# Table look-ups by one-hot products in a DLRM tower: seven features for two batch tiles at once in float32r, all feature evictions on ScalarE

## The chip, the core and the metric

One core of a Trainium2 chip runs the whole program. The metric is device time in microseconds (us). The kernel before takes 440.86 us, the median of three runs (440.52 to 442.08). The execution that was profiled took 439.46 us, and its span, from the first to the last instruction, is 437.6 us.

## What is computed

```python
e = stack([tbl_i[ids[:, i]] for i in range(26)])      # 2048 x 26 x 128, float32
sd = einsum('bfd,bd->bf', e, dense)                   # 26 dots with the dense row
ss = einsum('bfd,bgd->bfg', e, e)                     # all pairs of features
z = concat([dense, sd, upper triangle of ss])         # 128 + 26 + 325
h = relu(concat([z, dense]) @ W_top1 + b_top1)        # 607 -> 512
h = relu(h @ W_top2 + b_top2)                         # 512 -> 256
y = h @ W_top3                                        # 256 -> 1
```

Feature f of the kernel is row `ids[:, f - 1]` of `tbl_(f-1)`; feature 0 is the dense row. The tables have 1000, 1250, 12500 or 125000 rows of 128 float32 values.

## The kernel before

The batch of 2048 is 16 tiles of 128 rows, and two buffers (u = 0, 1) take turns. A tile has five stages.

- **Cold features** (20, in `COLD_GROUPS`, five groups of four) are gathered from HBM: one `indirect_dma_start` on GpSimd (L314) per feature and tile, so 20 per tile, into `rows[u]`. Gathering for tile t + 2 starts when DVE has copied its ids (`stage_rows`, L366), which waits for the last transposes of tile t. TensorE transposes each group (`transposes`, L645) into one of two PSUM banks `tp`.
- **Hot features** (6, in `HOT_GROUPS`, tables of 1000 rows) are looked up by products (`onehot_products`, L634). At the start each table is split into three bf16 parts (ACT L515, DVE L436 and L440). Per tile DVE compares the float16 ids with the row numbers (`make_onehot`, L383, 16 instructions of 125x384 in bf16). A feature is then 8 chunks of 125 rows by 3 parts, 24 products of 128 columns. They are made one tile ahead, between the gram of one tile and the transposes of the next.
- **Eviction**: DVE empties bank 0 of `tp`, ACT empties bank 1, into `feats[u]` (L344, L515).
- **Gram** (`gram_half`, L664): four halves of 8 float32 matmuls into two PSUM buffers `gp`. For each, DVE and ACT both copy half of it into `dots[u]` (L335, L515). SP packs `dots` into `z` by 11 DMAs per tile (L267).
- **The layers** of tile t - 2 run between the transposes (layer 1, L674 and L676) and the halves of the gram (layers 2 and 3, L686 and L699).

The order on each engine is the program's order, and the middle tiles are a hardware loop over pairs of tiles. ACT converts the ids of a later tile to float16 (`convert_ids`, 125x768) behind the dense copy of each tile. For the last tile SP issues 7 of the 11 packing DMAs and GpSimd 4.

Of the kernel before, what the change touches and what calls it, by code (L numbers as in the profile page):

```python
# [7 lines left out]
P = 128  # L8


HOT_GROUPS = ((22, 23, 25), (9, 15, 18))
COLD_GROUPS = ((1, 2, 3, 4), (5, 6, 7, 8), (10, 11, 12, 13), (14, 19, 20, 21), (16, 17, 24, 26))
K = 125


def build(nc, io):
    fp32, i32, bf16, fp16 = mybir.dt.float32, mybir.dt.int32, mybir.dt.bfloat16, mybir.dt.float16
# [16 lines left out]

    rows_of = {f: io[f"tbl_{f - 1}"].shape[0] for group in HOT_GROUPS for f in group}
    chunks_of = {f: -(-n // K) for f, n in rows_of.items()}
    assert all(n % K == 0 and n <= 1250 for n in rows_of.values())
    hot = [f for group in HOT_GROUPS for f in group]
    cold = [f for group in COLD_GROUPS for f in group]
    assert sorted(hot + cold) == list(range(1, NF))  # L40
    HOT, NH, NC = len(hot), len(HOT_GROUPS), len(COLD_GROUPS)

    CH = min(chunks_of.values())
    CHMAX = max(chunks_of.values())
    ends_of = [max(chunks_of[f] for f in group) for group in HOT_GROUPS]

# [7 lines left out]
    def long_ones(g):  # L54
        return [s for s, f in enumerate(HOT_GROUPS[g]) if chunks_of[f] > CH]

    def onehot_at(g, s, c):

        if c < CH:
            return (c * len(HOT_GROUPS[g]) + s) * P  # L60
        extra = long_ones(g)
        return (CH * len(HOT_GROUPS[g]) + (c - CH) * len(extra) + extra.index(s)) * P

    def onehot_columns(g):
        return (CH * len(HOT_GROUPS[g]) + (ends_of[g] - CH) * len(long_ones(g))) * P

    EACH = NC + NH  # L70

    def bank_and_turn(u, k, t, kind, i):

        if kind == "cold":
            special = {0: (0, 1, 3, 5, 6)[i], 1: EACH + NH + i, TILES - 1: NH + EACH * (TILES - 1) + i}
            c = EACH * u + NH + NH + i
        else:
            special = {0: (2, 4)[i], 1: EACH + i, 2: EACH + NH + NC + i}
            c = EACH * u - EACH + NH + i
        if isinstance(t, int) and t in special:  # L80
            return special[t] % 2, special[t] // 2
        return c % 2, EACH * k + c // 2

    def of_tile(t, u, k):

        return 1 - u, k + u, t + 1
# [18 lines left out]
    LAYER1_AFTER = (0, 1, 2, 3)  # L105
    LAYER1_AFTER_LAST = (0, 1, 2, 2)
    BY_POOL = 4
# [15 lines left out]
    with ctx:  # L123
# [3 lines left out]
        def sem(name):  # L127
# [11 lines left out]
        hot_ids = [sb(f"hot_ids{u}", [P, HOT * P], i32) for u in range(2)]  # L139
        hot_ids16 = [sb(f"hot_ids16_{u}", [K, HOT * P], fp16) for u in range(2)]  # L140
        onehot = [sb(f"onehot{g}", [K, onehot_columns(g)], bf16) for g in range(NH)]
        feats = [sb(f"feats{u}", [P, P * PAD]) for u in range(2)]
        dots = [sb(f"dots{u}", [P, (NF - 1) * P]) for u in range(2)]
        z = [sb(f"z{u}", [P, ZC * P]) for u in range(2)]
        w1a = sb("w1a", [P, N1])
        w1b = sb("w1b", [P, N1])
# [22 lines left out]
        split = [sem(f"split{i}") for i in range(3)]  # L169
        split_rest = sem("split_rest")  # L170
# [8 lines left out]
        hot_ids_loaded = [sem(f"hot_ids_loaded{u}") for u in range(2)]  # L179
# [5 lines left out]
        onehot_ready = [sem(f"onehot_ready{g}") for g in range(NH)]  # L185
# [5 lines left out]
        packed_by_pool = sem("packed_by_pool")  # L191
# [14 lines left out]
            (w1a[:, :], w1[0:D, :]),  # L206
            (w1b[:, :], w1[D + PAIRS:, :]),
# [15 lines left out]

        block = ctx.enter_context(nc.Block())

        def over_tiles(eng, tile, first=None, between=None):

            (first or tile)(0, 0, 0)
            tile(1, 0, 1)
            if between:  # L230
                between()
            with eng.Fori(1, TILES // 2 - 1) as k:
                tile(0, k, 2 * k)
                tile(1, k, 2 * k + 1)
            tile(0, TILES // 2 - 1, TILES - 2)
            tile(1, TILES // 2 - 1, TILES - 1)
# [8 lines left out]

        staged, room = [], [(d, (NF - 1) * P) for d in dots] + [(stage, CHMAX * D)]
        for f in hot:
# [13 lines left out]
        def load_hot_ids(eng, u, t):  # L261
            eng.dma_start(hot_ids[u][:, :], io["hot_ids"][bass.ds(t, 1), :].partition_broadcast(P)) \
               .then_inc(hot_ids_loaded[u], 16)

        def pack_piece(eng, u, piece, done):
            f, width, g, n, c, row = piece
            eng.dma_start(z[u][row:row + n * width, c * P:(c + 1) * P], dots[u][g:g + n, f * P:(f + width) * P]) \  # L267
               .then_inc(done, 16)

        @block.sync  # L270
        def _(sp):
# [4 lines left out]
            for u in range(2):  # L276
                load_hot_ids(sp, u, u)
# [11 lines left out]
            with nc.allow_non_contiguous_dma(reason="biases and W_top3: a few words per partition, once"):  # L289
                for dst, src in weight_loads:  # L290
                    sp.dma_start(dst, src).then_inc(weights_loaded, 16)

            def pack(u, k, t):
# [3 lines left out]
                for piece in pieces if there(t + 1) else pieces[:-BY_POOL]:  # L297
# [528 lines left out]
```

## Time and profile before

| | |
|---|---|
| median of three runs | 440.86 us |
| the profiled execution, its span | 439.46 us, 437.6 us |
| TensorE busy | 87% of the span |
| GpSimd busy (only gathers), without the time between gathers | 71% |
| VectorE busy | 52% |
| ScalarE busy | 41% |
| from the last gather's end to the last instruction | 28.7 us |

TensorE is the busiest by the page, but GpSimd also needs 0.30 us between any two gathers that counts as idle. So the two have to be compared by the time that a tile takes on each, not by the busy share.

### The profile page before, as it was taken

The numbers are of one execution on the slowest core, as the hardware profiler recorded it, in microseconds if no ns is written. First come the engines' busy times: TensorE is split into PE (matmuls) and PEld (weight loads), VectorE is DVE, ScalarE is ACT, GpSimd is POOL, SyncE is SP. The second block draws the span as 40 slices with busy tenths as digits, with TensorE's granted clock in tenths as the row PEclk, the third lists the DMA queues.
The fourth block names the chain that finished last, engine by engine and source line by source line (L and its number), as shares of the span: only waits on it lengthen the run. The fifth ranks groups of instructions, "written<-read, shape, count | busy, mean of one in ns | idle before, by whom it ended". The sixth has DMA issues, their size and how long they took to land.

```text
span 437.6 us, 11157 instructions
## 1 busy us (share of the span) xinstructions
PE 378.8 (87%) x4450; PEld 372.6 (85%) x4450; DVE 229.6 (52%) x572; ACT 178.5 (41%) x322; POOL 311.1 (71%) x331
## 2 busy tenths in 40 slices
PE   0076889989989898989899898989899898988597
PEld 0065888989989898989899898989899898988596
DVE  5566534765463727465564727374655636344052
ACT  3453341444353444344452534354443434346051
POOL 5877777777777777777777777777777777777210
PEclk9998899999999999999999999999999999999889
DMA  7994221323323232323223142323223231222100
GB/s 191 284 275 102 76 72 51 93 67 81 80 53 108 53 101 56 101 59 91 66 54 106 49 107 53 98 59 98 62 73 84 54 106 49 71 57 66 31 10 10
DMA packets 29510, 36.74 MB, mean 84 GB/s; under 512 B 8983, under 2 KB 21589, under 8 KB 29364
## 3 DMA queue, kind: packets, MB, share of 16 engines
q0 software_dynamic: 10368, 21.03, 18.4%
q1 hardware_dynamic: 17108, 9.95, 9.2%
q10 hardware_dynamic: 2016, 5.51, 4.0%
q8 instruction: 13, 0.21, 0.2%
q14 instruction: 5, 0.04, 0.0%
HBM read 33.37 MB, written 0.01 MB: 76 GB/s over the span
## 4 chain that ended last, share of the span: by engine, by line
PE 40%; POOL 38%; issue 16%; DMA 2%; DVE 2%; ACT 0%; POOLq 0%; DVEq 0%
POOL rows L314 38%; PE tp L634 16%; PE gp L664 12%; PE h1p L676 4%; PE tp L645 3%; DMA rows<-in_tbl,idx 2%; PE h2p L686 2%; PE h1p L674 1%; DVE feats L344 1%; PE gp L785 1%; DVE onehot L383 0%; ACT feats L515 0%; DVE w1z L390 0%; PE gp L776 0%; PE h1p L686 0%
## 5 line engine op out<-in xcount | busy, mean ns | idle before, releaser
L314 POOL DMA_INDIRECT rows<-in_tbl,idx x320 | 308.0, 963 | 99.3 <-issue 96.0
L664 PE MATMUL gp<-feats 128*123 128x104 f32 x1024 | 122.9, 278 | 21.2 <-ACT feats L515 8.6
L634 PE MATMUL tp<-onehot,table_part 125*128 125x128 bf16 x2304 | 135.0, 222 | 7.0 <-issue 6.1
L634 PEld LDWEIGHTS tp<-onehot,table_part 125*128 125x128 bf16 x2304 | 133.6, 100 | 7.8 <-issue 7.8
L664 PEld LDWEIGHTS gp<-feats 128*123 128x123 f32 x1024 | 118.0, 194 | 24.3 <-issue 24.3
L515 ACT ACTIVATE dots<-gp 27x208 f32<-27x208 f32 x128 | 79.3, 620 | 86.9 <-PE gp L664 86.2
L515 ACT ACTIVATE feats<-tp 128x256 f32<-128x256 f32 (+2 forms) x87 | 56.5, 722 | 141.8 <-PE tp L634 75.1
L344 DVE COPY feats<-tp 128x256 f32<-128x256 f32 (+2 forms) x89 | 54.8, 671 | 113.2 <-PE tp L634 69.5
L335 DVE COPY dots<-gp 27x208 f32<-27x208 f32 x128 | 77.3, 604 | 62.1 <-PE gp L664 61.2
L645 PE MATMUL tp<-ident,rows 128*128 128x128 f32 x320 | 49.3, 277 | 26.4 <-DMA rows<-in_tbl,idx 24.3
L383 DVE TENSOR_SCALAR onehot<-hot_ids,row_of 125x384 bf16<-125x384 f16 x256 | 66.0, 321 | 4.7 <-ACT hot_ids L515 4.7
L645 PEld LDWEIGHTS tp<-ident,rows 128*128 128x128 f32 x320 | 37.0, 143 | 28.0 <-issue 19.0
L676 PE MATMUL h1p<-z,w1z 126*128 126x128 f32 x360 | 50.0, 274 | 0.0
L676 PEld LDWEIGHTS h1p<-z,w1z 126*128 126x128 f32 x360 | 45.0, 191 | 0.0
L686 PE MATMUL h2p<-h,w 128*128 128x128 f32 x248 | 30.8, 277 | 1.6 <-ACT h L533 1.2
L686 PEld LDWEIGHTS h2p<-h,w 128*128 128x128 f32 x248 | 29.0, 192 | 1.8 <-ACT h L533 1.4
L674 PE MATMUL h1p<-dense,w1d 128*128 (+1 forms) x120 | 23.2, 275 | 0.0
L533 ACT ACTIVATE h<-h1p,b 128x128 f32<-128x128 f32 x60 | 16.9, 369 | 3.1 <-PE h1p L676 3.1
L674 PEld LDWEIGHTS h1p<-dense,w1d 128*128 128x128 f32 x120 | 18.1, 191 | 0.0
L515 ACT ACTIVATE table_part<-dots 125x1024 bf16<-125x1024 f32 x12 | 12.1, 1050 | 12.5 <-DMA dots<-in_tbl 12.1
L408 DVE TENSOR_SCALAR h<-h2p,b 128x128 f32<-128x128 f32 x30 | 9.1, 347 | 12.3 <-PE h2p L686 12.2
L515 ACT ACTIVATE hot_ids<-hot_ids 125x768 f16<-125x768 int32 x16 | 13.6, 853 | 0.0
(35 smaller groups left out, 65.1 us busy)
## 6 DMA issues: line engine op xcount, KB each, us to landing
hot_ids<-in_hot_ids ACTq DMA_DIRECT2D x14, 384.0 KB
rows<-in_tbl,idx POOLq DMA_INDIRECT x320
dots<-in_tbl SPq DMA_DIRECT2D x6, 448.0 KB
dense<-in_dense_by_tile SPq DMA_DIRECT2D x1, 1024.0 KB, 12.7
hot_ids<-in_hot_ids SPq DMA_DIRECT2D x2, 384.0 KB
z<-dots SPq DMA_DIRECT2D x16, 39.0 KB
w<-in_W_top SPq DMA_DIRECT2D x1, 512.0 KB
z<-dots SPq DMA_DIRECT2D x16, 30.0 KB
```

The source lines that it names most:

```text
L314: pool.indirect_dma_start(rows[u][:, row_at[f] * D:(row_at[f] + 1) * D], None, io[f"tbl_{f - 1}"][:, :], bass.IndirectOffsetOnAxis(idx[u][ ...
L335: last = copy(dst[0:NF, h * HALF:(h + 1) * HALF, :, j], src[j * PAD:j * PAD + NF, :, j * (NF - 1):(j + 1) * (NF - 1)])
L344: last = copy(dst[:, f:f + (n - 1) * step + 1:step, :], src[:, at:at + n, :])
L383: made = dve.tensor_scalar(onehot[g][:, to:to + n * P], hot_ids16[u][:, at + lo * P:at + (lo + n) * P], row_of32[0:K, c:c + 1], None, ALU. ...
L515: return act.activation(dst, src, ACT.Copy)
L533: act.activation(h1[:, c * P:(c + 1) * P], h1p[:, c * P:(c + 1) * P], ACT.Relu, bias=b1[:, c:c + 1]).then_inc(h1_relu, 1)
L634: last = pe.matmul(tp[b][:, s * P:(s + 1) * P], part[:, rows_at:rows_at + D], onehot[g][:, hots:hots + P], start=c == 0 and i == 0, stop=c ...
L645: last = pe.transpose(tp[b][:, m * P:(m + 1) * P], rows[u][:, row_at[f] * D:(row_at[f] + 1) * D], ident[:, :])
L664: last = pe.matmul(gp[h % 2][0:P - PAD + NF, c * P:c * P + PER * (NF - 1)], feats[u][:, b * PAD:(b + PER - 1) * PAD + NF], batch[:, b:b + ...
L674: pe.matmul(out, w1d[:, c * P:(c + 1) * P], dense[:, bass.ds(t * P, P)], start=True, stop=False)
L676: last = pe.matmul(out, w1z[0:zrows[q], q * N1 + c * P:q * N1 + (c + 1) * P], z[u][0:zrows[q], q * P:(q + 1) * P], start=False, stop=q == ...
L686: last = pe.matmul(out, w2[:, q * N2 + c * P:q * N2 + (c + 1) * P], h1[:, q * P:(q + 1) * P], start=q == 0, stop=q == C1 - 1)
```

## The change

It does these things together:

1. The products take **seven** features, in pairs (`HOT_PAIRS`), for **two tiles at once**: the moving operand is 256 columns, the table is in **two float32r parts** (was three of bf16), and the one-hot tiles are float32r. Feature 24 has a table of 1250 rows, so 10 chunks. Per pair of tiles that is (6 x 8 + 10) x 2 = 116 products.
2. **19** features are gathered per tile; the last group has three.
3. **ACT evicts all** of `tp`, both banks; DVE none.
4. DVE makes the one-hot tiles of two tiles at once: 24 instructions of 125x512 and 10 of 125x256 per pair, those of the first two `HOT_PAIRS` between the grams of the pair's tiles, the others at the start of the next pair.
5. ACT converts the ids for two tiles in one instruction (125x1792), behind the gram of the first tile. SP loads these ids, no longer ACT.
6. `dots` is one tensor, the second tile of a pair at partition 32; the tables are staged in `rows[1]`, `w1ab`, `dots` and `stage`, and the rows of `W_top1` for the dense features are loaded last.
7. The last tile's packing is split over SP, ACT and GpSimd (4, 4 and 3 DMAs).

The diff, cut to the tables, the one-hot tiles and the order on DVE (`next_ids_and_tiles`), the order of a pair on ACT (`pair`), the products on TensorE and the last packing:

```diff
-HOT_GROUPS = ((22, 23, 25), (9, 15, 18))
-COLD_GROUPS = ((1, 2, 3, 4), (5, 6, 7, 8), (10, 11, 12, 13), (14, 19, 20, 21), (16, 17, 24, 26))
+HOT_PAIRS = ((9, 15), (18, 22), (23, 25), (24,))
+COLD_GROUPS = ((1, 2, 3, 4), (5, 6, 7, 8), (10, 11, 12, 13), (14, 19, 20, 21), (16, 17, 26))
...
-        parts = [sb(f"table_part{i}", [K, TABLE], bf16) for i in range(3)]
+        parts = [sb(f"table_part{i}", [K, TABLE], fp32r) for i in range(2)]
...
+                for c in range(chunks[i]):
+                    made = dve.tensor_scalar(onehot[v][:, c * wide[i]:(c + 1) * wide[i]],
+                                             hot_ids16[:, at:at + wide[i]], row_of32[0:K, c:c + 1], None,
+                                             ALU.is_equal)
+            def next_ids_and_tiles(k):
+                next_rows(0, k)
+                copy_grams(0, 2 * k)
+                if there(2 * k + 2):
+                    for i in range(2):
+                        make_onehot(k + 1, i)
+                next_rows(1, k)
+                copy_grams(1, 2 * k + 1)
...
+            def pair(k):
+                for u in range(2):
+                    t = 2 * k + u
...
+                    place_dense(u, t)
+                    for i in range(NC):
+                        if u == 0 and i < NH:
+                            empty_hot(k, i)
...
+                        empty_cold(k, u, i)
+                    if there(t - 2) and there(t + 1):
+                        relu1(t - 2)
+                    copy_grams(u, t)
+                    if u == 0 and there(t + 2):
+                        convert_ids(k + 1)
...
+                for m, f in enumerate(HOT_PAIRS[i]):
...
+                    for c in range(chunks[i]):
+                        rows_at, hots = table_at[f] + c * D, c * wide[i] + m * 2 * P
+                        for n, part in enumerate(parts):
+                            last = pe.matmul(tp[b][:, m * 2 * P:(m + 1) * 2 * P], part[:, rows_at:rows_at + D],
+                                             onehot[v][:, hots:hots + 2 * P], start=c == 0 and n == 0,
+                                             stop=c == chunks[i] - 1 and n == 1)
...
+        def pack_last(eng, queue):
+            eng.wait_ge(gram_copied_dve, HALVES * TILES + 2)
+            eng.wait_ge(gram_copied_act, HALVES * TILES + 2)
+            for piece in last_pieces[queue]:
+                pack_piece(eng, 1, piece, (packed_by_pool if queue == "pool" else last_packed)[piece[4]])
```

ScalarE (ACT) in the loop, second tile of a pair, before: `128x2x128` and `128x128` are evictions of a hot group, the `128x4x128` ones of cold groups.

```order
L515 ACTIVATE feats<-tp 128x2x128
L515 ACTIVATE feats<-tp 128x128
L515 ISA
L515 ACTIVATE feats<-dense 128x128
L515 ACTIVATE hot_ids_1<-hot_ids 125x768
L351 REGISTER_ALU
L515 ACTIVATE feats<-tp 128x4x128
```

The same place of the changed kernel, from the last gram copies of the pair's first tile on:

```order
L477 ACTIVATE dots<-gp 27x8x26 x2
L481 ISA
L485 ISA
L477 ACTIVATE hot_ids<-hot_ids 125x1792
L477 ISA
L477 ACTIVATE feats<-dense 128x128
L477 ACTIVATE feats<-tp 128x4x128
L492 REGISTER_ALU
L477 ACTIVATE feats<-tp 128x4x128 x2
```

The conversion, now of 1792 columns, stands ahead of all five evictions of the pair's second tile, and no hot group lies between the gram and these transposes any more.

VectorE (DVE) in the changed kernel, between the gram copies of the first and of the second tile of a pair:

```order
L342 COPY dots<-gp 27x8x26 x2
L364 REGISTER_ALU
L368 REGISTER_ALU
L370 TENSOR_SCALAR onehot<-hot_ids,row_of 125x512 x8
L368 REGISTER_ALU
L370 TENSOR_SCALAR onehot<-hot_ids,row_of 125x512 x8
L406 REGISTER_ALU
L357 ISA
L357 COPY idx<-ids_all 128x26
L412 ISA
L342 COPY dots<-gp 27x8x26 x2
```

Sixteen one-hot instructions in one piece now stand ahead of the id copy that lets GpSimd go on and of the next gram copies; before, they stood in shares of 3 to 6 between evictions:

```order
L383 TENSOR_SCALAR onehot<-hot_ids_1,row_of 125x384 x5
L351 REGISTER_ALU
L344 COPY feats<-tp 128x2x128 x2
L383 TENSOR_SCALAR onehot<-hot_ids_1,row_of 125x384 x4
L366 ISA
L366 COPY idx<-ids_all 128x26
L383 TENSOR_SCALAR onehot<-hot_ids_1,row_of 125x384 x4
```

## Rows read from the trace of the kernel before

**Rows 1.** The page: busy time and share of each engine.

```profile
PE 378.8 (87%) x4450; PEld 372.6 (85%) x4450; DVE 229.6 (52%) x572; ACT 178.5 (41%) x322; POOL 311.1 (71%) x331
```

**Rows 2.** Busy time in eight consecutive tiles: stretch, engines, clock, DMA; sum below.

```profile
155.30:179.70 24.40, 22.97 (x283) 22.76 (x281) 12.88 (x34) 10.79 (x20) 18.61 (x20) 1.00 0.28 78
...
sum 194.26, PE 183.31 PEld 181.65 DVE 108.68 ACT 82.46 POOL 147.09; mean PE 22.91 PEld 22.71 DVE 13.58 ACT 10.31 POOL 18.39
```

**Rows 3.** Groups by line and form: count, busy us, mean ns, idle before.

```profile
L314 POOL DMA_INDIRECT rows<-in_tbl,idx x320 | 308.0, 963 | 99.3 <-issue 96.0 <-DVE idx L366 3.3
L515 ACT ACTIVATE dots<-gp 27x208 f32<-27x208 f32 x128 | 79.3, 620 | 86.9 <-PE gp L664 86.2
L383 DVE TENSOR_SCALAR onehot<-hot_ids,row_of 125x384 bf16<-125x384 f16 x256 | 66.0, 321 | 4.7 <-ACT hot_ids L515 4.7
L515 ACT ACTIVATE feats<-tp 128x512 f32<-128x512 f32 x25 | 27.0, 1079 | 31.5 <-PE tp L645 20.1 <-issue 11.1
L515 ACT ACTIVATE hot_ids<-hot_ids 125x768 f16<-125x768 int32 x16 | 13.6, 853 | 0.0
```

**Rows 4.** Timeline of one middle tile: start, length, engine, instructions, idle before.

```profile
203.73 8.20 PE L634 MATMUL tp<-onehot,table_part 125*128 125x128 bf16 x144
211.77 0.61 PE L645 MATMUL tp<-ident,rows 128*128 128x128 f32 x4
212.22 0.39 PE L674 MATMUL h1p<-dense,w1d 128*128 x2
...
213.11 0.60 PE L645 MATMUL tp<-ident,rows 128*128 128x128 f32 x4
...
219.14 1.94 PE L664 MATMUL gp<-feats 128*123 128x104 f32 x16 [1.43 <-ACT feats L515]
220.91 1.97 PE L686 MATMUL h2p<-h,w 128*128 128x128 f32 x16
```

**Rows 5.** Timeline: gathers beside DVE instructions with SBUF operands.

```profile
11.28 1.20 DVE L436 TENSOR_TENSOR dots<-dots,table_part 125x1024 f32<-125x1024 f32 x1
11.58 1.72 POOL L314 DMA_INDIRECT rows<-in_tbl,idx  x1 [0.30 <-issue]
...
92.36 1.53 DVE L383 TENSOR_SCALAR onehot<-hot_ids,row_of 125x384 bf16<-125x384 f16 x6 [0.24 <-ACT hot_ids L515]
93.43 1.05 POOL L314 DMA_INDIRECT rows<-in_tbl,idx  x1 [0.30 <-issue]
```

**Rows 6.** Timeline of the start.

```profile
1.20 0.89 SPq L262 DMA_DIRECT2D hot_ids<-in_hot_ids  x2
3.65 1.17 POOL L314 DMA_INDIRECT rows<-in_tbl,idx  x1 [2.08 <-DVE idx L366]
5.26 1.28 ACT L515 ACT_TABLE_LOAD   x1 [5.26 <-DMA hot_ids<-in_hot_ids]
28.77 24.27 SPq L291 DMA_DIRECT2D w1z<-in_W_top  x32
45.47 8.73 PE L664 MATMUL gp<-feats 128*123 128x104 f32 x64 [2.25 <-issue]
82.34 8.20 PE L634 MATMUL tp<-onehot,table_part 125*128 125x128 bf16 x144
```

**Rows 7.** Timeline of the end.

```profile
397.99 0.60 PE L645 MATMUL tp<-ident,rows 128*128 128x128 f32 x4
407.95 0.94 POOL L314 DMA_INDIRECT rows<-in_tbl,idx  x1 [0.30 <-issue]
410.50 0.66 PE L645 MATMUL tp<-ident,rows 128*128 128x128 f32 x4 [3.44 <-DMA rows<-in_tbl,idx]
412.43 10.09 PE L664 MATMUL gp<-feats 128*123 128x104 f32 x64 [1.27 <-issue]
426.15 1.14 ACT L533 ACTIVATE h<-h1p,b 128x128 f32<-128x128 f32 x4 [2.34 <-PE h1p L676]
434.95 0.52 PEld L705 LDWEIGHTS h2p<-w,h 128*128 128x128 f32 x4 [0.64 <-DVE h L503]
```

More of the change, by code:

```diff
@@ L30, in build @@
     assert TILES % 2 == 0 and TILES >= 6 and D == P
-    rows_of = {f: io[f"tbl_{f - 1}"].shape[0] for group in HOT_GROUPS for f in group}
+    hot = [f for pair in HOT_PAIRS for f in pair]
+    cold = [f for group in COLD_GROUPS for f in group]
+    assert sorted(hot + cold) == list(range(1, NF))
+    rows_of = {f: io[f"tbl_{f - 1}"].shape[0] for f in hot}
     chunks_of = {f: -(-n // K) for f, n in rows_of.items()}
     assert all(n % K == 0 and n <= 1250 for n in rows_of.values())
[L38 to L43, printed above, removed]
+    HOT, NH, NC = len(hot), len(HOT_PAIRS), len(COLD_GROUPS)
     CHMAX = max(chunks_of.values())
-    ends_of = [max(chunks_of[f] for f in group) for group in HOT_GROUPS]
+    chunks = [chunks_of[pair[0]] for pair in HOT_PAIRS]
+    wide = [2 * P * len(pair) for pair in HOT_PAIRS]
+    assert all(chunks_of[f] == chunks[i] for i, pair in enumerate(HOT_PAIRS) for f in pair)
     table_at, columns = {}, 0
@@ L52, in build, with bank_and_turn, slot_and_turn @@
     row_at = {f: i for i, f in enumerate(cold)}
[L54 to L86, printed above, removed]
+    BATCHES = []
+    for i in range(NC):
+        if i < NH:
+            BATCHES.append(("hot", i))
+        BATCHES.append((0, i))
+    BATCHES += [(1, i) for i in range(NC)]
+    EACH = len(BATCHES) // 2
+    assert len(BATCHES) % 2 == 0
+    def bank_and_turn(k, kind, i):
+        n = BATCHES.index((kind, i))
+        return n % 2, EACH * k + n // 2
+    def slot_and_turn(k, i):
+        return i % 2, NH // 2 * k + i // 2
+    assert NH % 2 == 0
     pieces, c, row = [], 0, 0
@@ L222, in build, with over_pairs @@
                                          w1[first:first + g0 + n - g, :]))
+        weight_loads += [(w1ab[:, 0:N1], w1[0:D, :]), (w1ab[:, N1:], w1[D + PAIRS:, :])]
         block = ctx.enter_context(nc.Block())
-        def over_tiles(eng, tile, first=None, between=None):
-            (first or tile)(0, 0, 0)
-            tile(1, 0, 1)
+        def over_pairs(eng, pair, first=None, between=None):
+            (first or pair)(0)
             if between:
@@ L232, in over_tiles @@
             with eng.Fori(1, TILES // 2 - 1) as k:
[L233 to L236, printed above, removed]
+                pair(k)
+            pair(TILES // 2 - 1)
         def there(t):
@@ L243, in table_of @@
             return tensor[:, table_at[hot[s]]:table_at[hot[s]] + chunks_of[hot[s]] * D]
-        staged, room = [], [(d, (NF - 1) * P) for d in dots] + [(stage, CHMAX * D)]
-        for f in hot:
+        staged = [rows[1][0:K, s * CHMAX * D:s * CHMAX * D + chunks_of[hot[s]] * D] for s in range(2)]
+        room = [(w1ab, 2 * N1), (dots, (NF - 1) * P), (stage, CHMAX * D)]
+        for f in hot[2:]:
             n = chunks_of[f] * D
@@ L391, in _ @@
             dve.wait_ge(first_ids_loaded, 16)
-            for u in range(2):
-                stage_rows(u, u)
+            stage_rows(0, 0)
             for u in range(2):
@@ L495, in _, with pair @@
+            def pair(k):
+                for i in range(2, NH):
+                    make_onehot(k, i)
+                next_ids_and_tiles(k)
+            over_pairs(dve, pair, pair0)
             relu2(TILES - 2)
@@ new lines, in pair @@
+            def pair(k):
+                for u in range(2):
+                    t = 2 * k + u
+                    behind = there(t - 2)
+                    for i in range(NC):
+                        if u == 0 and i < NH:
+                            onehot_products(k, i)
+                        if i == NC - 2 and not there(t + 1):
+                            layer2(t - 2)
+                        transposes(k, u, i)
+                        if i == 0 and behind:
+                            layer1_wait(u, k - 1)
+                        for c in range(C1):
+                            if behind and (LAYER1_AFTER if there(t + 1) else LAYER1_AFTER_LAST)[c] == i:
+                                last = layer1_chunk(u, t - 2, c, h1p[:, c * P:(c + 1) * P])
+                                if c == C1 - 1:
+                                    last.then_inc(h1_ready, 1)
+                    gram_wait(u, k, t)
+                    for h in range(HALVES):
+                        gram_half(u, t, h)
+                        if behind and there(t + 1):
+                            if h == 0:
+                                layer2(t - 2)
+                            if h == 2:
+                                layer3(t - 2)
```

373 lines of the change are left out of this document (127 added, 246 removed).

## The prediction

> **What bounds the kernel now.** I read the busy shares first [rows 1]: TensorE 87%, GpSimd 71%. They mislead, so the second view is the busy time by tile [rows 2]. Eight tiles take 194.26 us, 24.28 each, of which TensorE is busy 22.91, at a granted clock of 1.00. The reader is to see that TensorE is nearly full and neither DVE (13.6) nor ACT (10.3) is. The third is the groups by form [rows 3]: the 320 gathers are busy 308.0 us, with 99.3 us between them, of which only 3.3 waits for ids. So GpSimd runs from its first gather to its last. One takes 0.94 us [rows 7] and 0.30 more, about 1.25: 20 take 25.0 us, a little more than TensorE's 24.28. TensorE starts its steady pace late (its tile 2 begins at 82.34, rows of the start [rows 6]) and catches up with the gathers only at the end, where it waits 3.44 us for the last rows [rows 7]. Both limits end nearly together, and a change has to move both.
>
> The timeline of a tile [rows 4] splits TensorE's time: products 8.04 (203.73 to 211.77), five groups of transposes at 0.45, four of layer 1 at 0.89, four gram halves at 1.77, layer 2 at 1.8, and a stall of 1.43 ahead of the gram, where it waits for ACT's last eviction.
>
> **The change, part by part, per pair of tiles.**
>
> *Gathers.* 19 for 20: 304 x 1.248 = 379.4 us in all, 20 us less.
>
> *Products.* Before, 288 in 2 x 8.04 = 16.1 us, 56 ns each. After, 116 of 256 columns. No row has a float32r product. From below: the bf16 rate, 2 x 56 = 112 ns. From above: float32 transposes take 0.45/4 = 111 ns for 128 columns [rows 4], so 222 ns for 256. Between them decides what those 111 ns are. Four float32 products of one moving column still follow each other by (0.52 - 0.19)/3 = 110 ns by their weight loads [rows 7], so 110 ns is what loading 128 float32 columns takes, and says nothing of the moving side. A load of 110 ns hides under 256 columns at the bf16 rate. I take 111 ns: 12.9 us, 3.2 less. The page "TensorE: Matmul & The Clock Gate" of the Trainium skill, section Back-to-back issue gap, has 262 cycles for 256 columns, an estimate of 109 ns; with it the pair would be 0.2 us shorter.
>
> *Transposes.* Two fewer: 0.2 less.
>
> *Evictions and conversion.* ACT takes all groups (1.08 for 512 columns [rows 3], about 0.8 for the last group of three). A group of transposes and a part of layer 1 last 1.34, so ACT keeps up, and the first tile of a pair stalls 1.4 as now. Not so the second. From the end of the first tile's gram, ACT needs 0.2 to see it, 1.26 for the last copies (2 x 0.62, [rows 3]), the conversion of 1792 columns (0.85 for 768, so 1.0 ns a column and 1.85), 0.43 for the dense copy and 1.08 for the first eviction: 4.8. TensorE has only two banks and is through with two groups after 2.7, so its third group waits until 5.1: a stall of 2.5. Then ACT goes on at 1.08 and ends its fifth eviction at 9.0; with 0.3 until TensorE sees it the gram starts at 9.35, for 5.65 of work: 3.7 of stall in place of 1.4. Behind the conversion are queued all evictions of that tile, and DVE's one-hot tiles. Before, the products (8.04) lay between gram and transposes and hid the conversion.
>
> *One-hot tiles on DVE.* Now DVE makes 16 per tile of 384 columns in bf16, in shares that hold nobody up; six in a row take 1.53 [rows 5], 0.24 each without the last one's tail. No row has a float32r output. From below 0.24 us for one; from above the rate of the float32 subtraction of the tables (1.20 for 1024 columns [rows 5], 1.04 ns a column, 0.15 fixed): 0.69 for 512. The present rate fits four columns a cycle of 1.04 ns (0.10 + 0.14), so half of that, 0.41, lies between. I take 0.41, as only the output has widened: 6.5 us for the sixteen. They run from 3.3 to 9.8 us after the gram's end and the next gram copy is due at 11.3, so nothing waits. The page "VectorE: DVE Perf Modes" of the Trainium skill, section Mode 2x_2P, lets a one-source instruction between SBUF operands run at two a cycle in float32; it gives the same as my choice.
>
> *DVE against GpSimd.* Gathers last longer only beside DVE work of this kind [rows 5]: 1.72 beside a table subtraction, 1.05 beside one-hot tiles. From 60 us on the trace has 17 gathers of over 0.97 us (the first at 68.78, the last at 360.46), 16 of them beside one-hot tiles, and 2.2 us in all. If a longer instruction hits more often and for longer, wide ones (0.27 of streaming for 0.10) may cost 6 to 14 us in all. Then the last gather ends at 3.65 + 379.4 + 2.5 (table stage) + 2 to 14 = 388 to 400, and the gram, 13.6 us behind it as now (408.9 to 422.5 [rows 7]), at 401 to 413. TensorE's own chain ends its gram at 413 (below), so this is hidden, just. The page "SBUF — State Buffer" of the Trainium skill, section Who interferes with whom, says that a two-port DVE instruction shuts GpSimd out for its whole length; the stretches by 0.1 agree, and it speaks for the upper end.
>
> *Start.* SP issues the same loads and two more table pieces; the weights (24.27 for the first-layer rows [rows 6]) end near 54, two more by 57, and only then come the ids of pair 1. These took 4.1 at the start (1.20 to 5.26 [rows 6]), so they land at 61. ACT converts until 62.9, evicts until 68.4; the second gram runs from 68.8 at the pace of the first one, 8.73 [rows 6], until 77.5; its copies, `w1d` and the way back take 2.3. Pair 1 starts at 79.8, for 82.3.
>
> *End.* Packing over three queues: SP's 7 DMAs at 0.8 become 4, but TensorE was busy meanwhile with layers 1 and 2. ACT's four DMAs (0.6 each by GpSimd's) now stand ahead of its relu (426.15 [rows 7]), due 1.5 us after them. Between 0.3 less and 0.9 more; I take +0.4.
>
> **The sum.** A pair: 48.56 - 3.2 - 0.2 + 2.3 (second tile) + 0.2 (shorter cover for the hot eviction of one feature) = 47.7. Six pairs from 79.8 end at 366.0. In the last pair the first tile takes 12.9 + 2.1 + 3.6 + 7.1 + 1.9 + 1.4 = 29.0, to 395.0. The second took 14.44 before its gram (397.99 to 412.43 [rows 7]), less the 3.44 for the rows, plus 0.9 for evictions by one engine: 11.9. Its gram is 7.1 without the slow clock after that wait (10.09 now). It ends at 414. Then 15.1 as now (422.5 to 437.6) and 0.4: a span of 429.5, an execution of 431.4 (1.86 more, as now), and by the ratio of median to profiled run (440.86/439.46) **433 us**. A difference of 0.5%, 2.2 us, is about what the measurement tells from none.
>
> **Rivals.**
>
> *One-hot tiles at the float32 rate* (the other side). At 0.69 the sixteen take 11.0, from 3.3 to 14.3 after the gram's end. Copy, relu, copy (1.2, 1.3, 1.2) and the way back bring the fourth half of the second gram to 18.6, where TensorE would be there at 16.5: 2.1 per pair, plus 2 at the start: 7 x 2.1 + 2 = 17, **450 us**. It decides from about 0.56 us for 512 columns. For it: the output is 4 bytes; against it: only one operand is read.
>
> *The clock drops in the 2.5 us stall.* After waits of 3.4 the gram took 10.09 for 7.1. Stalls of 1.43 leave the clock at 1.00 [rows 2]; 2.5 lies between. At 1.7 per pair: **445 us**.
>
> *Float32r at 222 ns.* 12.9 more per pair, seven pairs: **523 us**. For it: all 4-byte instructions here take 110. Against it: the weight load explains that.
>
> *The stall behind the conversion is hidden.* Then the gathers bound: last gram at 402, **421 us**. For it: the evictions could overlap better than my bank arithmetic; against it: ACT's order is fixed.
>
> **Chances.** Forecast 0.57, one-hot rate 0.13, clock 0.12, float32r 0.08, hidden stall 0.10. Faster: forecast and hidden stall, and a little of the clock case less a little of the forecast's upper edge: 0.66. Within 0.5% (438.7 to 443.1): 0.12. Slower 0.22. The range goes from the gather bound to the one-hot case, 421 to 449; the forecast's own is 425 to 439.
>
> **What would show it.** A product every 0.11 us; one-hot tiles of 512 near 0.41; a pair of 47.7 us with TensorE waiting for ACT's feats some 2.5 us in the second tile, right behind the conversion; GpSimd waiting for ids or ending well before the last gram; no wait for rows at the end; pair 1 near 80. I am wrong if a product takes over 0.12, if the gram waits for DVE copies, or if the clock is below 1.00 in the loop.

## The result and the profile after

Median after **450.31 us** (449.62 to 452.05, 4 runs), before 440.69 (439.91 to 442.08, 4 runs) beside it: ratio 1.0221, 95% interval 1.0181 to 1.0260. Forecast were 433 and "faster"; the time lies just above the range. It meets the number of a rival, 450 for slow one-hot tiles, but by chance: what that rival says did not happen (a one-hot instruction takes 0.40 us, below). The profiled execution has a span of 447.8 us, where the sum of the prediction had 429.5. Some executions of a kernel are slower than the rest, at a lower granted clock: the intervals of ratios, here and below, leave them out, the medians hold all, and the profiles of four kernels below (ids on 128 partitions, reordered, early conversion, long wait) are of such slow executions.

The page's busy line of the changed kernel, against [rows 1]:

```profile
PE 368.3 (82%) x3058; PEld 357.7 (80%) x3058; DVE 214.7 (48%) x494; ACT 226.8 (51%) x398; POOL 326.0 (73%) x314
```

TensorE has 10.5 us less to do, as meant. GpSimd has 14.9 more, though 16 gathers are gone. The chain of work that ended last, as shares of the span, before and after:

```profile
PE 40%; POOL 38%; issue 16%; DMA 2%; DVE 2%; ACT 0%; POOLq 0%; DVEq 0%
POOL 70%; issue 23%; PE 4%; DMA 1%; ACTq 1%; ACT 1%; DVE 0%; POOLq 0%
```

After the change it runs through the gathers and the gaps between them ("issue") nearly from end to end. One pair in the middle, against the tiles of [rows 2] (stretch, engines, clock, DMA):

```profile
185.00:232.20 47.20, 44.18 (x385) 43.22 (x384) 25.39 (x60) 27.19 (x49) 36.54 (x36) 1.00 0.28 76
```

A pair takes 47.2 us, 1.4 less than two tiles before (48.56), and 47.7 was forecast. TensorE is idle for 3.0 us of it. The first such pair takes 48.7 (clock 0.72 in its first 6 us) and one late pair 53.8, by a wait for rows (below); the other four take 47.2 to 47.3. So TensorE's own pace is not where the 18 us went. The groups, against [rows 3] (count, busy us, mean ns, idle before):

```profile
L320 POOL DMA_INDIRECT rows<-in_tbl,idx x304 | 323.5, 1064 | 94.6 <-issue 91.4 <-DVE idx L357 3.1
L580 PE MATMUL tp<-onehot,table_part 125*128 125x256 f32 x928 | 123.3, 292 | 27.4 <-DVE table_part L422 20.5 <-DVE onehot L370 2.6 <-DVE w1d L449 2.3
L370 DVE TENSOR_SCALAR onehot<-hot_ids,row_of 125x512 fp32r<-125x512 f16 x192 | 77.9, 481 | 55.8 <-ACT hot_ids L477 34.5 <-PE tp L580 21.3
L477 ACT ACTIVATE hot_ids<-hot_ids 125x1792 f16<-125x1792 int32 x8 | 13.8, 1731 | 11.4 <-DMA hot_ids<-in_hot_ids 11.3
```

The first row is one loss: a gather lasts 1064 ns in the mean, for 963. The end of the last row is the other: 11.3 us of waiting for ids. Both in the timeline. The start, against [rows 6], with the size of an ids' load before and after:

```profile
hot_ids<-in_hot_ids SPq DMA_DIRECT2D x2, 384.0 KB
hot_ids<-in_hot_ids SPq DMA_DIRECT2D x8, 875.0 KB
12.81 1.28 ACT L477 ACT_TABLE_LOAD   x1 [12.81 <-DMA hot_ids<-in_hot_ids]
58.34 0.62 SPq L250 DMA_DIRECT2D hot_ids<-in_hot_ids  x1
69.48 1.70 ACT L477 ACTIVATE hot_ids<-hot_ids 125x1792 f16<-125x1792 int32 x1 [11.34 <-DMA hot_ids<-in_hot_ids]
76.99 9.78 PE L610 MATMUL gp<-feats 128*123 128x104 f32 x64 [1.08 <-issue]
89.07 2.23 PE L580 MATMUL tp<-onehot,table_part 125*128 125x256 f32 x10 [2.30 <-DVE w1d L449]
```

The ids of pair 0 are there at 12.8 (5.3 before). Those of pair 1 are issued at 58.3 and land at 69.5, and pair 1 starts at 89.07: 9.3 later than forecast and 6.7 later than the same place before. Then the middle of a pair, against [rows 4, 5]:

```profile
217.82 6.42 DVE L370 TENSOR_SCALAR onehot<-hot_ids,row_of 125x512 fp32r<-125x512 f16 x16 [1.64 <-ACT hot_ids L477]
219.22 0.63 PE L591 MATMUL tp<-ident,rows 128*128 128x128 f32 x4 [1.66 <-ACT feats L477]
219.52 1.28 POOL L320 DMA_INDIRECT rows<-in_tbl,idx  x1 [0.30 <-issue]
221.10 3.29 POOL L320 DMA_INDIRECT rows<-in_tbl,idx  x1 [0.30 <-issue]
223.34 1.94 PE L610 MATMUL gp<-feats 128*123 128x104 f32 x16 [0.80 <-ACT feats L477]
...
232.22 4.04 PE L580 MATMUL tp<-onehot,table_part 125*128 125x256 f32 x32
236.10 0.60 PE L591 MATMUL tp<-ident,rows 128*128 128x128 f32 x4
```

The gather at 221.10 lasts 3.29 us and ends at 224.39, just behind the one-hot batch (224.24). One like it, of 2.5 to 4.9 us, stands in each batch between a pair's grams. Of 304 gathers some 70 touch a one-hot batch; together they last 33.6 us longer than 0.945 each (before: 84, and 2.1). The last rows of the kernel, against [rows 7]:

```profile
321.63 0.90 PE L591 MATMUL tp<-ident,rows 128*128 128x128 f32 x3 [5.65 <-DMA rows<-in_tbl,idx]
...
333.29 4.04 PE L580 MATMUL tp<-onehot,table_part 125*128 125x256 f32 x32
354.06 1.94 PE L610 MATMUL gp<-feats 128*123 128x104 f32 x16 [0.32 <-ACT feats L477]
380.58 4.04 PE L580 MATMUL tp<-onehot,table_part 125*128 125x256 f32 x32
...
418.64 0.94 POOL L320 DMA_INDIRECT rows<-in_tbl,idx  x1 [0.30 <-issue]
421.31 0.55 PE L591 MATMUL tp<-ident,rows 128*128 128x128 f32 x3 [1.83 <-DMA rows<-in_tbl,idx]
422.92 8.74 PE L610 MATMUL gp<-feats 128*123 128x104 f32 x64 [1.06 <-issue]
```

The last gather ends at 419.58 (forecast 388 to 400), and TensorE waits for rows four times, 8.1 us in all, from 315 on. Behind such waits the clock is lower: 0.81 from 315 to 333, and the last gram takes 8.74 us for 7.1.

The account against the forecast, along TensorE: pair 1 +9.3; the last gram's end 431.66 for 414, so +8.4 more behind that start, by the waits for rows and the slow stretches behind them; the tail 16.1 for 15.5, +0.6. That is the 18.3. Along GpSimd: all gathers together last 9.7 us longer than 0.945 each before 60 us, where the forecast had 2.5, and 26.2 behind it, where it had 2 to 14.

### The profile page after: what moved, and what is told of

The parts are those of the page before. It is cut to its first block, busy times and chain, and to the rows that moved or that the text cites. A ratio compares the mean times of both kernels' runs of the same rounds, so it can differ in the third digit from the quotient of the medians.

```text
span 447.8 us, 8299 instructions
## 1 busy us (share of the span) xinstructions
PE 368.3 (82%) x3058; PEld 357.7 (80%) x3058; DVE 214.7 (48%) x494; ACT 226.8 (51%) x398; POOL 326.0 (73%) x314
## 4 chain that ended last, share of the span: by engine, by line
POOL 70%; issue 23%; PE 4%; DMA 1%; ACTq 1%; ACT 1%; DVE 0%; POOLq 0%
POOL rows L320 70%; PE gp L610 2%; ACTq L255 1%; PE h2p L632 1%; DMA rows<-in_tbl,idx 1%; DMA ids_all<-in_ids 0%; PE gp L713 0%; ACT dots L477 0%; ACT h L508 0%; PE h1p L632 0%; PE h2p L651 0%; POOLq L220 0%; PE tp L591 0%; DVE h L465 0%; DVE h L461 0%
## 5 line engine op out<-in xcount | busy, mean ns | idle before, releaser
L320 POOL DMA_INDIRECT rows<-in_tbl,idx x304 | 323.5, 1064 | 94.6 <-issue 91.4
L477 ACT ACTIVATE feats<-tp 128x256 f32<-128x256 f32 (+2 forms) x176 | 103.7, 727 | 96.3 <-PE tp L580 81.1
L580 PE MATMUL tp<-onehot,table_part 125*128 125x256 f32 x928 | 123.3, 292 | 27.4 <-DVE table_part L422 20.5
L580 PEld LDWEIGHTS tp<-onehot,table_part 125*128 125x128 f32 x928 | 117.0, 196 | 29.1 <-issue 25.4
L370 DVE TENSOR_SCALAR onehot<-hot_ids,row_of 125x512 fp32r<-125x512 f16 (+1 forms) x272 | 102.1, 450 | 69.8 <-ACT hot_ids L477 34.5
L591 PEld LDWEIGHTS tp<-ident,rows 128*128 128x128 f32 x304 | 35.3, 145 | 43.5 <-issue 31.8
L357 DVE COPY idx<-ids_all 128x26 int32 (+1 forms) x16 | 3.0, 190 | 55.0 <-PE tp L591 54.8
L477 ACT ACTIVATE hot_ids<-hot_ids 125x1792 f16<-125x1792 int32 x8 | 13.8, 1731 | 11.4 <-DMA hot_ids<-in_hot_ids 11.3
L255 POOL DMA_DIRECT2D z<-dots x3 | 1.8, 609 | 14.1 <-ACT dots L477 14.1
```

The lines of the kernel that those rows point to most:

```text
L320: pool.indirect_dma_start(rows[u][:, row_at[f] * D:(row_at[f] + 1) * D], None, io[f"tbl_{f - 1}"][:, :], bass.IndirectOffsetOnAxis(idx[u][ ...
L370: made = dve.tensor_scalar(onehot[v][:, c * wide[i]:(c + 1) * wide[i]], hot_ids16[:, at:at + wide[i]], row_of32[0:K, c:c + 1], None, ALU.i ...
L477: return act.activation(dst, src, ACT.Copy)
L580: last = pe.matmul(tp[b][:, m * 2 * P:(m + 1) * 2 * P], part[:, rows_at:rows_at + D], onehot[v][:, hots:hots + 2 * P], start=c == 0 and n ...
L591: last = pe.transpose(tp[b][:, m * P:(m + 1) * P], rows[u][:, row_at[f] * D:(row_at[f] + 1) * D], ident[:, :])
```

## The experiments

**Theory A**, formed from these rows: two limits of their own, TensorE's late start by the ids' load, and GpSimd slowed by the one-hot batches. **Theory B**: one of them carries all, or neither does. Each section below sharpens both for its kernel. Each kernel's ratio is to runs of before beside it (medians 439.16 to 441.93 us). "Longest" is the longest gather behind 100 us.

| kernel | median us (runs) | ratio to before, 95% | pair 1 starts | last gather ends | longest |
|---|---|---|---|---|---|
| changed kernel | 450.31 (4) | 1.022 [1.018, 1.026] | 89.07 | 419.6 | 4.87 |
| ids on 128 partitions | 442.91 (10) | 1.005 [1.000, 1.010] | 79.50 | 416.1 | 4.87 |
| few one-hots | 440.47 (11) | 1.001 [0.998, 1.005] | 92.92 | 400.5 | 1.21 |
| both | 427.08 (4) | 0.970 [0.962, 0.978] | 76.72 | 392.8 | 1.19 |
| one-hots spread | 441.19 (10) | 1.005 [1.000, 1.010] | 84.58 | 412.2 | 3.09 |
| 128-column products | 443.8 (1) | | 88.70 | 415.3 | 3.65 |
| 256-wide one-hots | 447.29 (4) | 1.017 [1.012, 1.022] | 91.34 | 401.1 | 1.05 |
| 128 partitions and 256 wide | 433.48 (4) | 0.984 [0.978, 0.990] | 79.55 | 389.3 | 1.03 |
| reordered | 437.21 (4) | 0.981 [0.973, 0.989] | 70.64 | 411.4 | 4.95 |
| early ids | 427.29 (4) | 0.968 [0.962, 0.974] | 73.14 | 385.3 | 1.03 |
| early conversion | 454.60 (4) | 1.029 [1.021, 1.037] | 71.97 | 428.0 | 9.29 |
| **short wait** | **419.38** (4) | **0.951** [0.942, 0.960] | 72.60 | 386.0 | 1.02 |
| long wait | 429.82 (4) | 0.972 [0.961, 0.982] | 73.06 | 386.7 | 1.01 |

### The ids' load: 128 partitions

```diff
-        hot_ids = sb("hot_ids", [K, HOT * 2 * P], i32)
+        hot_ids = sb("hot_ids", [P, HOT * 2 * P], i32)
-            ... io["hot_ids"][bass.ds(k, 1), :].partition_broadcast(K)
+            ... io["hot_ids"][bass.ds(k, 1), :].partition_broadcast(P)
-                copy(hot_ids16[:, :], hot_ids[:, :])
+                copy(hot_ids16[:, :], hot_ids[0:K, :])
```

> The changed kernel with one edit: the ids for a pair are loaded into 128 partitions instead of 125 (the same data, 896 KB). Theory A (GpSimd's chain of 304 stretched gathers sets the end): the load lands within 5 us instead of 11, ACT starts near 5 instead of 12.8, and the second pair starts near 80 instead of 89; but the last gather still ends near 419 (it starts at 3.8 and never waits), TensorE waits longer for rows, and the time stays within 2 us of 450. Theory B (the late second pair sets the end, the stretches are hidden): 441.

Timeline of this kernel, and one stretch in which its load runs (windows: DMA share and GB/s last); then the same of the changed kernel:

```profile
51.98 1.36 SPq L250 DMA_DIRECT2D hot_ids<-in_hot_ids  x1
59.48 1.70 ACT L477 ACTIVATE hot_ids<-hot_ids 125x1792 f16<-125x1792 int32 x1 [7.53 <-DMA hot_ids<-in_hot_ids]
79.50 2.76 PE L580 MATMUL tp<-onehot,table_part 125*128 125x256 f32 x14 [2.32 <-DVE w1d L449]
52.50:59.00 6.50, 0.00 (x0) 0.00 (x0) 0.00 (x0) 0.00 (x0) 4.98 (x6) 0.80 0.91 292
```

```profile
59.00:69.00 10.00, 0.00 (x0) 0.00 (x0) 0.00 (x0) 0.00 (x0) 7.56 (x9) 0.66 0.70 191
```

With three more partitions the load lands 7.5 us after its issue, for 11.1, at 292 GB/s for 191. Of the kernels below, the three others on 125 partitions that still load these ids behind the weights have 11.3 to 14.2, the three others on 128 have 5.7 to 8.2. It is also issued 6.4 us sooner, as pair 0's ids come sooner too (ACT's table load waits until 6.58, for 12.81). Pair 1 starts at the forecast's time, but by two misses that cancel: the load is issued 5 us sooner than forecast and takes 3.4 longer. The page "DMA: Bandwidth & Descriptors" of the Trainium skill, section "Why a DMA increments its semaphore by 16 and not by 1", says that a DMA is spread over the largest number of engines up to 16 that divides its outer dimension; by that rule it is 5 for 125 and 16 for 128. These rates and the DMA share, 0.70 for 0.91, agree in direction only: 5 of 16 would be 0.31, and gathers and packing run beside the load in both.

The time is 442.91: theory A said 450, which is missed, and theory B 441, which is near, but not for its reason. The gathers still bind: TensorE now waits 11.6 us for rows, for 8.1. Of the 5.2 us by which the span is shorter, 3.5 are the last gather's end (416.1 for 419.6) and 1.6 the last gram, which takes 7.10 for 8.74.

### The one-hot batches: fewer, and both edits together

From pair 1 on only the first one-hot instruction of each of a pair's four sets is made; 30 of 34 are left out.

```diff
-                for c in range(chunks[i]):
+                for c in range(chunks[i] if isinstance(k, int) and k == 0 else 1):
```

> The changed kernel, but from the second pair on DVE makes only the first one-hot instruction of each set and leaves out the other 30 of 34 per pair, so the products read one-hot tiles of the first pair. Theory A (wide one-hot instructions back to back shut GpSimd out): no gather over 1.5 us after the start, the last gather ends near 390 instead of 419.6, the end is then set by TensorE, 47.8 a pair from 89 on: 441. Theory B (late second pair alone): gathers are shorter too, but the time was already TensorE's: 450. A third, that gathers are slowed by DMA traffic and not by DVE: stretches of 2.5 to 4.9 us stay, 450.

> Both edits together (ids in 128 partitions, and 30 of 34 one-hot instructions per pair left out from the second pair on). If the two causes are what made the forecast miss, this is the forecast's own case: second pair near 80, 47.7 a pair, last gather near 390, about 432. If something else costs time (the products at 121 ns, the end) it stays over 438.

The gathers of the kernel with few one-hots, and of the one with both edits:

```profile
L320 POOL DMA_INDIRECT rows<-in_tbl,idx x304 | 297.0, 977 | 101.9 <-issue 90.2 <-DVE idx L357 11.7
```

```profile
L320 POOL DMA_INDIRECT rows<-in_tbl,idx x304 | 296.8, 976 | 94.5 <-issue 91.4 <-DVE idx L357 3.0
76.72 5.42 PE L580 MATMUL tp<-onehot,table_part 125*128 125x256 f32 x32 [2.30 <-DVE w1d L449]
```

The mean falls from 1064 to 977 ns, so the one-hots are what stretches the gathers. Gathers slowed by DMA traffic, the third explanation, are out, as the long ones are gone. Theory A's 441 came (440.47), though pair 1 starts 3.9 us later than it said; its load took 14.2 us. By the ratios the ids alone are worth 1.7% of the time before, the one-hots alone 2.1, and both 5.2: more than the sum, since of two limits that end close together the later one counts. In time, 128 partitions are worth 7.4 us beside the long gathers and 13.4 without them. With both gone the last gather ends at 392.8 and the time is 427, a little under the forecast and the 432 expected here. This is the case that was forecast, and it shows which two steps failed.

### Can the batches stay wide and be spread?

Complete kernel: ids on 128 partitions, ACT converts ahead of the gram copies, DVE makes the one-hots in twos, behind each gram copy and each group of transposes.

```diff
-                copy_grams(0, 2 * k)
-                if there(2 * k + 2):
-                    for i in range(2):
-                        make_onehot(k + 1, i)
+                copy_grams(0, 2 * k, lambda h: make_onehot(k + 1, 0, 2 * h, 2 * h + 2) if more else None)
+                if more:
+                    for i in range(NC - 1):
+                        b, turn = bank_and_turn(k, 1, i)
+                        dve.wait_ge(tp_ready[b], turn + 1)
+                        make_onehot(k + 1, 1, 2 * i, 2 * i + 2)
```

> A complete kernel: ids in 128 partitions; ACT converts ahead of the gram copies of the pair's first tile instead of behind them; DVE makes the sixteen one-hot instructions in twos, behind the four gram copies of the first tile and the first four transposes of the second. If back-to-back one-hot instructions starve GpSimd (theory A), gathers beside pairs of them last at most 1.5 us, the 2.5 us stall of TensorE behind the conversion goes too, a pair takes 46, and the time is 425 to 432. If only the total of DVE's two-port time counts, the gathers stretch by the same 30 us in smaller pieces and the time stays near 448.

```profile
206.42 0.85 DVE L371 TENSOR_SCALAR onehot<-hot_ids,row_of 125x512 fp32r<-125x512 f16 x2
...
208.33 3.47 DVE L371 TENSOR_SCALAR onehot<-hot_ids,row_of 125x512 fp32r<-125x512 f16 x8
208.61 2.94 POOL L320 DMA_INDIRECT rows<-in_tbl,idx  x1 [0.30 <-issue]
```

Missed by 9 us. The groups were through when DVE came, so four twos ran as one batch of eight, and the gather that began in it ended with it (211.55, the batch at 211.80). Twos that stayed apart cost up to 0.8 us each.

### Does the weight load set the products' pace?

Products behind the first chunk move 128 columns, not 256, so the second tile's share of them is left out.

```diff
+                            n_cols = 2 * P if c == 0 else P
-                            ... tp[b][:, m * 2 * P:(m + 1) * 2 * P], part[...], onehot[v][:, hots:hots + 2 * P]
+                            ... tp[b][:, m * 2 * P:m * 2 * P + n_cols], part[...], onehot[v][:, hots:hots + n_cols]
```

> The changed kernel, but in every product chunk after the first of a feature only the first 128 of the 256 moving columns are multiplied (the look-ups of the pair's second tile are left out but for their first chunk). It measures what the 121 ns of a float32r product are. If the weight load of 128 four-byte columns sets them, a product of 128 columns still takes 110 to 121 ns. If the moving side sets them at one column a cycle, it takes about 60. If float32r is slower under 256 columns, it takes over 121.

```profile
232.05 3.78 PE L581 MATMUL tp<-onehot,table_part 125*128 125x256 f32 x32
235.67 0.62 PE L592 MATMUL tp<-ident,rows 128*128 128x128 f32 x4
```

The next group begins 3.62 us behind the first of 32 products, for 3.88 (232.22 to 236.10) with 256 columns: 113 ns for 121. Halving the moving side takes away 8 ns, so it doesn't set the pace. What is left, 113 ns, is close to the 110 ns at which products of one moving column follow each other [rows 7]. That it is the weight load is argued, as in the prediction; a fixed cost of each product would look the same here.

### Narrow one-hots, then the start

Complete kernels: each 512-wide instruction is made as two of 256, with the ids on 125 partitions and on 128.

```diff
-                    made = dve.tensor_scalar(onehot[v][:, c * wide[i]:(c + 1) * wide[i]], ...
+                    for x in range(0, wide[i], 2 * P):
+                        made = dve.tensor_scalar(onehot[v][:, c * wide[i] + x:c * wide[i] + x + 2 * P], ...
```

> The changed kernel with each 512-wide one-hot instruction made as two of 256 (same result, 58 instructions per pair for 34). Theory A, sharpened: it is the instruction of 512 columns (0.27 us of two-port streaming of every 0.40) that starves GpSimd, not the sum of the one-hot work; the profiles have 0 us of stretch in 17 to 20 gathers beside 256-wide ones and 20 to 26 us in 40 to 58 gathers beside 512-wide ones. Then no gather after the start is over 1.1 us, the last one ends near 395, TensorE sets the end from 89 on with about 1 us more per pair for DVE's longer run: 441 to 447. If the total two-port time counts, stretches stay near 30 us and the time at 450 or above.

> A complete kernel: one-hot instructions of 256 columns and the ids in 128 partitions. Sharpened theory A: the same pair, begun 12 us earlier: 427 to 434, as the run that left one-hot work out (427.1) plus up to 1 us per pair. If starvation needs only total work: 443 as with the ids alone.

The first row is of the kernel with narrow one-hots alone, the two below of the one with both:

```profile
L320 POOL DMA_INDIRECT rows<-in_tbl,idx x304 | 291.2, 958 | 108.3 <-issue 90.2 <-DVE idx L357 18.1
```

```profile
257.93 9.87 DVE L371 TENSOR_SCALAR onehot<-hot_ids,row_of 125x256 fp32r<-125x256 f16 x32 [1.64 <-ACT hot_ids L478]
258.46 0.94 POOL L320 DMA_INDIRECT rows<-in_tbl,idx  x1 [0.30 <-issue]
```

No gather is stretched, through a batch of 9.87 us. GpSimd now waits 18.1 us for ids, and TensorE never waits for rows, so the gathers bind no more and TensorE's late start does: 447, at the upper end of the 441 to 447 expected. With the start mended too it is 433, faster than before. The price is on DVE: 32 at 0.308 are 9.9 us for 6.4.

The next kernel, upon both of these edits, went for three things at once: SP loads the ids of pair 1 ahead of the weights, ACT converts ahead of the last hot group's eviction, and DVE makes the first set ahead of the gram copies, the second right behind them.

```diff
+            sp.wait_ge(hot_ids16_ready, 1)
+            load_hot_ids(sp, 1)
...
+                    make_onehot(k + 1, 0, 0, 4)
                 next_rows(0, k)
+                    make_onehot(k + 1, 0, 4)
                 copy_grams(0, 2 * k)
-                    for i in range(2):
+                    for i in range(1 if early else 0, 2):
                         make_onehot(k + 1, i)
```

> A complete kernel: as the one before it, and SP loads the ids of pair 1 ahead of the weights, ACT converts ahead of the last hot group's eviction, DVE makes the first one-hot set of the next pair before the gram copies of the first tile. TensorE then has neither the 10 to 15 us wait in the first pair nor the 2.5 us stall per pair, and the gathers (304 x 1.25 = 380 from 3.7 on, plus 10 at the start) bound the kernel: last gather at 394, 26 behind it, 420 plus 2: 420 to 425. If TensorE's chain still bound it, 415 to 420 would show no wait for rows; if the moved work delays the gram copies, over 428.

```profile
206.58 4.23 DVE L374 TENSOR_SCALAR onehot<-hot_ids,row_of 125x256 fp32r<-125x256 f16 x16
206.68 4.95 POOL L322 DMA_INDIRECT rows<-in_tbl,idx  x1 [0.30 <-issue]
```

The start came (70.64), the 420 to 425 didn't (437), and the long gathers came back, with instructions of 256 columns. What is different is the end of the batch's row: no bracket, so no wait stands ahead of it. It follows DVE's gram copies without a gap, and runs at 0.26 us each. Of seven such batches from 50 us on six are like this; the one at 361.84 has no wait either, runs at 0.31 and holds no gather. Batches that follow a wait ran at 0.30 to 0.32.

### What lets a batch hold GpSimd up

Three edits, one upon the other, starting from the kernel with 128 partitions, 256-wide one-hots: the early load alone; then the conversion ahead of the gram copies, so that the batch of 32 stands ready; then a wait ahead of that batch.

```diff
+            sp.wait_ge(hot_ids16_ready, 1)
+            load_hot_ids(sp, 1)
```

> The kernel with the ids on 128 partitions and one-hot instructions of 256 columns, and one edit more: SP loads the ids of pair 1 ahead of the weights, so that pair 1 no longer waits for them. Nothing moves inside a pair, and each large one-hot batch still follows a wait of DVE's (for ACT's conversion, or for products). Theory A (start and GpSimd are two separate limits; 256-wide batches that follow a wait leave the gathers at 0.94 us): pair 1 starts at 70 to 71 as in the reordered kernel, for 79.55; everything on TensorE behind it moves by the same 9 us; the last gather stays at 389 to 390; the span is 433.3 - 9 = 424 and the median near 425, ratio 0.965. Theory B (whether a 256-wide batch shuts GpSimd out is a matter of the phase between gathers and batches, which this shift changes): gathers of 3 to 5 us come back, the last one ends after 400, and the median is 432 or more.

```diff
+                    if u == 0 and there(t + 2) and not (isinstance(k, int) and k == 0):
+                        convert_ids(k + 1)
                     copy_grams(u, t)
```

> The kernel with early ids, and one edit more: from pair 1 on ACT converts the next ids ahead of the gram copies of a pair's first tile, not behind them. So the batch of 32 one-hot instructions of 256 columns stands ready right behind DVE's gram copies, with no wait ahead of it, and ACT's evictions of the second tile start 1.75 us earlier. Theory A (a batch that follows DVE's gram copies without a wait runs at 0.26 us each and shuts GpSimd out; seen in the reordered kernel): one gather per pair lasts 8 to 9 us, some 7 us more each, the last gather ends at 389 + 6 x 7 = 431 and the median is about 455. Theory B (in the reordered kernel it was the splitting of the first batch, or the phase, and not the missing wait): the batch runs at 0.30 to 0.31 us each, the gathers stay at 0.94 us, and the median is 1 to 6 us below that of the kernel with early ids, 419 to 424.

```diff
                     dve.wait_ge(hot_ids16_ready, k + 1)
+                    if not isinstance(k, int) or k > 1:
+                        dve.wait_ge(dense_placed, 2 * k)
```

> The kernel with early ids and early conversion, and one edit more: ahead of the batch of 32 one-hot instructions DVE waits until ACT has placed the dense column of the pair's second tile, which ends 0.4 to 0.5 us after DVE's last gram copy. The work is the same, the batch starts about 0.5 us later. Theory A (what lets a batch shut GpSimd out is that it stands ready right behind the gram copies): the wait is enough, the batch runs at 0.30 to 0.31 us each, no gather lasts over 1.3 us, the last one ends near 386, and the median is 419 to 424, the best of all. Theory B (the early conversion changes something else, and the gathers starve for another reason than the missing wait): five or six gathers of 9 us as without it, and a median near 455.

In the fourth the wait is for ACT's first eviction instead (`tp_copied`):

> The same with a longer wait: DVE waits until ACT has evicted the first group of features of the second tile, 1.6 us behind the last gram copy, which is as long as DVE waits in the kernel with the conversion behind the gram copies. Theory A: as with the short wait, no gather over 1.3 us, median 419 to 424. If the length of the wait is what matters (0.5 us is too short, 1.6 is enough), this one is free of long gathers and the one with the short wait is not. Theory B: five or six gathers of 9 us here too, median near 455.

Early conversion, then short wait, the batch behind the first tile's gram copies:

```profile
256.12 9.05 POOL L322 DMA_INDIRECT rows<-in_tbl,idx  x1 [0.30 <-issue]
256.61 8.44 DVE L373 TENSOR_SCALAR onehot<-hot_ids,row_of 125x256 fp32r<-125x256 f16 x32
```

```profile
244.69 10.05 DVE L375 TENSOR_SCALAR onehot<-hot_ids,row_of 125x256 fp32r<-125x256 f16 x32 [0.38 <-ACT feats L482]
L322 POOL DMA_INDIRECT rows<-in_tbl,idx x304 | 289.9, 954 | 94.5 <-issue 91.1
394.96 7.09 PE L617 MATMUL gp<-feats 128*123 128x104 f32 x64 [1.58 <-ACT feats L482]
```

Theory A's numbers came: 427 (425 said; pair 1 at 73.1 for 70 to 71), 455 (455 said), 419 (419 to 424 said). Without the wait five of six batches of 32 hold one gather for 9.05 to 9.29 us; the sixth (at 209.62) does not. With 0.36 to 0.39 us of waiting ahead none of six does, and that small wait turns 454.6 into 419.4. Where in a gather the batch begins doesn't tell them apart: 0.02 to 1.20 us after the last gather's start in the batches that shut GpSimd out, 0.41 to 1.17 in those that follow the short wait.

The long wait frees the gathers too, but its time was missed, 429.8. Its batch ends later, and TensorE's weight loads wait longer for DVE's gram copies (long wait, then short wait: us in total, times, longest):

```profile
PEld gp L618 <- DVE dots L344: 13.1, 11, 2.0
```

```profile
PEld gp L617 <- DVE dots L344: 7.0, 13, 0.9
```

A pair takes 48.0 us there (batches from 107.21 to 155.18) and 46.9 with the short wait (104.21 to 151.09). That is over half of the difference; another part is the granted clock, 0.96 to 0.97 in three of its pairs where the short wait has 1.00 in all. What lowers it there stays open, and the four executions with the long wait lie between 424.70 and 431.24 us.

## Why the prediction was wrong

- **Products, 111 ns.** Measured 121, so 12.9 us per pair are 14.0. A size: +1.1 per pair, and by the prediction's own sign (over 0.12 us) just wrong.
- **Conversion and evictions, +2.3.** The stall right behind the conversion is there, smaller: 1.66 us for 2.5, then 0.80 ahead of the gram; in all 2.5 for 3.7. And the first tile of a pair, taken at 1.4 "as now", waits 0.32 ahead of its gram and 0.25 ahead of its last transposes. TensorE's idle time is 3.0 us per pair for 2.7 before (2 x 1.37 [rows 2]), so the term was worth +0.3. It gave back more than the products cost, and the pair came out at 47.2. That this is so near to 47.7 is luck: two misses nearly cancel, and about 0.4 us is not assigned.
- **One-hots, 0.41, nothing waits.** Measured 6.42/16 = 0.40, and the next gram copy came in time. Right.
- **Clock.** 1.00 in the steady pairs, behind stalls of 1.66. Right there; that rival is out, and so are the one-hots at 0.69 and the products at 222 ns. But the prediction saw no wait for rows at the end, and behind these the clock was 0.81 (315 to 333).
- **Start: "so they land at 61", pair 1 at 79.8.** Failed: 69.5 and 89.07. I took the 4.1 us of the old load [rows 6] for the new one. But the old one brings 384 KB to 128 partitions, and the new one 875 KB to 125. It takes 11.1. With 896 KB to 128 partitions it takes 7.5, so 3.6 of the 7 us missed go away with the partitions; the rest comes with the size and the traffic beside it, which no run separates. The second gram, behind the wait, takes 9.78 for 8.73.
- **DVE against GpSimd: "6 to 14 us in all … hidden, just".** The step that failed most: 9.7 + 26.2 us, and the last gather at 419.6 for 388 to 400. I scaled the old stretches of 0.1 us by the instruction's length. But what holds a gather is not one instruction, it is the batch: 2.5 to 4.9 us at a time, 33.6 in all beside one-hots. (The sum also took 2 to 14 where the sentence ahead of it has 6 to 14.) The sentence cited from "SBUF — State Buffer" of the Trainium skill, that a two-port instruction shuts GpSimd out for its whole length, spoke for the upper end; the rows go beyond it, as a gather stays shut out over up to 32 instructions in a row. Both limits ended close together by the prediction's own sum, so any error here had to show. The rival on the slower side was the wrong one, too: it took a longer one-hot for DVE's own lateness and none for GpSimd's.
- **End, +0.4.** The tail grew by 0.6 (16.1 for 15.5). A size, right in kind.

Still open: why a batch with no wait ahead shuts GpSimd out and one 0.37 us later does not, why one of six escaped (and one of seven in the reordered kernel), and why 512-wide batches do it behind a wait of 1.64 as well. The runs show when it happens, not how the two engines take turns. Widths other than 256 and 512 weren't tried.

## What to carry to other kernels

When two engines end nearly together, price what the change does to the one that isn't being sped up, with its instructions' lengths taken in batches and not one by one. Where GpSimd issues gathers, look for the gather that ends with a run of DVE instructions between SBUF operands; here narrower instructions and a short wait ahead of the run, with the start mended and the conversion moved, took the changed kernel from 450 to 419. And compare each load's bytes and its partition count across a diff.

## What the runs showed of the hardware

- A gather of 0.94 us can last 9.29 beside 32 DVE instructions of 0.26, and stays at 0.94 to 1.02 beside 32 of 0.31.
- 875 KB to 125 partitions land in 11.1 us (up to 14.2 in other kernels here), 896 KB to 128 in 7.5 (5.7 to 8.2).
- A float32r product of 256 columns follows the one before in 121 ns, one of 128 in 113.
- A one-hot instruction of 512 columns into float32r takes 0.40 us, one of 256 columns 0.26 while GpSimd is shut out and 0.30 to 0.32 while it isn't.
